# A two-layer graph network kernel: the second layer's destination projection and node update made per block of 128 nodes inside the edge loop

## The chip, the cores and the metric

The kernel runs on one core of one Trainium2 chip. The metric is the device time of one execution in microseconds (us); lower is better. Engines are named as in the profile: PE (TensorE), PEld (its weight loads), DVE (VectorE), ACT (ScalarE), POOL (GpSimd), SP (SyncE, which issues DMAs only).

## What is computed

12,500 nodes with 96 features, 400,000 edges sorted by destination. Two graph layers, each followed by a residual and a layer norm over the features. Cut to what matters here (the first layer's three batch norms are left out):

```
# layer 0: messages relu([x[src], x[dst], edge_feat] @ W_msg + b), batch norm, segment_sum over dst, + node_feat
h1 = layernorm(x + layer0(x))
# layer 1
e = concatenate([h1[src], h1[dst]])
e = relu(e @ Wm1 + bm1) @ Wm2 + bm2
e = e * drop_mask                            # in_edge_attr, 400000 x 96
m = segment_sum(e, dst)
out = layernorm(h1 + relu(concatenate([h1, m]) @ Wu1 + bu1) @ Wu2 + bu2)
```

## The kernel before

**Stages.** A start (projections of x for sources and destinations), the edge loop of layer 0, a middle stage, the edge loop of layer 1, and an end stage. Work on nodes goes in 20 chunks of 5 node columns (125 partitions x 480 numbers); work on edges goes in G = 125 groups of 3,200 edges, each of STEPS = 5 steps of 5 tiles of 128 edges.

**The middle stage** (`middle_chunk` on each engine, `project(2)` on PE). For each chunk it loads the sums of layer 0 (`load_sums`, tile `s_ch`), makes h1 (DVE, ACT: tile `xs`), stores it (`store_h1`, DRAM `h1_rows`), transposes it and makes three products: the source projection (tile `u_st`, stored by `store_u` to `source_rows1`), the destination projection, split in three bf16 parts (tile `v_st`, stored by `store_v` to `dest_rows1`), and the share of h1 in the node update (kept in `h_all`).

**The edge loop of layer 1.** POOL gathers the source rows of a tile with one indirect DMA: 25 of them per group, into five slots of `grows`, one per step. SP runs one group ahead (`refill(i)`): it loads the edge indices of a slot once PE has used the slot's rows (`rows_used`), and the factors of a slot once the messages of the step before are scaled (`P_out`). The destinations of a group lie within a window of 128 nodes, whose rows SP loads from `dest_rows1` (`load_window`, tile `win_ld`); DVE copies them to `win`. PE runs in program order, per step j of group i with n = 5i + j: `onehot_T(n+1)`, transposes of the one-hot tiles of the next step; `X1(n)`, the hidden layer of this step, which waits for the gathered rows; `E1(n-1)`, the second product of the step before; `S1(n-2)`, the sum over edges of the step before that. ACT copies the transposed one-hot tiles and applies the relu; DVE makes the one-hot tiles and multiplies by the factors (tile `hm`), which sends `P_out`. The sums of a group of edges (`seg_sb`) are stored to `sums1` by SP in the third quarter of a later group.

The address of a window depends on data: SP reads the first destination of the group from DRAM into a register (`value_load`) before the DMA.

**The end stage** (`end_chunk`). For each of 20 chunks: load the sums and h1, transpose, two products, residual, layer norm, store.

The order of the work is the order in which each engine's instructions are written; semaphores tie the engines. The loop on SP that the prediction speaks of:

```python
            def refill(i, store):
                first = first_of(i)
                sp.wait_ge(L1.win_ready, i)
                load_window(first)
                for j in range(STEPS):
                    sp.wait_ge(L1.rows_used, ONE + STEPS * (i - 1) + j + 1)
                    load_indices(1, i, j)
                    if j:
                        sp.wait_ge(P_out, ONE + STEPS * (i - 1) + j)
                        load_factors(i, j - 1)
                    if j == 3 and store:
                        store_sums(i - 2)
                sp.wait_ge(P_out, ONE + STEPS * i)
                load_factors(i, STEPS - 1)
```

Of the kernel before, what the change touches and what calls it, by code (L numbers as in the profile page):

```python
# [16 lines left out]
def build_gnn(nc, x, src, dst, edge4, factors, W_node, b_node, g_node, beta_node, W_edge, b_edge, g_edge,  # L17
# [51 lines left out]
    drows = [dram(f"dest_rows{k}", (NR, PARTS * C), BF16) for k in range(2)]  # L69
# [4 lines left out]
    drows_v = [t[0:N, :].rearrange("(p j) c -> p (j c)", j=NT) for t in drows]  # L74
# [5 lines left out]
    with ctx:  # L80
# [16 lines left out]
        base_i = sb("base_i", [1, G], I32)  # L97
        base_f = sb("base_f", [1, G])
        base_all = sb("base_all", [P, G])
        carry_all = sb("carry_all", [P, G + 1])  # L100
# [26 lines left out]
        acc_sq = sb("acc_sq", [P, STC])  # L127
# [8 lines left out]
        h_all = sb("h_all", [NP, NT * C])  # L136
# [4 lines left out]
        r1 = [sb(f"r1{b}", [NP, CHC]) for b in range(2)]  # L141
        s_ch = [sb(f"s_ch{b}", [NP, CH, C1]) for b in range(2)]
# [48 lines left out]
        first_out, zero_in, param_in, dst_in, xall_in = (sem(n) for n in ("first_out", "zero_in", "param_in", "dst_in", "xall_in"))  # L191
# [5 lines left out]
        vh_ready = [sem(f"vh_ready{k}") for k in range(2)]  # L197
        r1_ready = [sem(f"r1_ready{k}") for k in range(2)]
        mid_ready = [sem(f"mid_ready{k}") for k in range(2)]
        low_ready = [sem(f"low_ready{k}") for k in range(2)]  # L200
# [15 lines left out]
        class EdgeSems:  # L216
# [30 lines left out]

        gen_in = ((stored[0], stored[1], ea_in), (rows_in[0], rows_in[1], factors_in[0]))
# [4 lines left out]
        y_scaled, y_added, y_ready, z_summed = (sem(n) for n in ("y_scaled", "y_added", "y_ready", "z_summed"))  # L253
        h1_out = [sem(f"h1_out{b}") for b in range(2)]
        m_in = [sem(f"m_in{b}") for b in range(2)]
        h1_in = [sem(f"h1_in{b}") for b in range(2)]
        o_out = [sem(f"o_out{b}") for b in range(2)]
        f_T, f_mT, f_z, f_zr, f_zT, f_zT_sb, f_o, f_y = (sem("f_" + n) for n in ("T", "mT", "z", "zr", "zT", "zT_sb", "o", "y"))


        norm_bnd, norm_agg, norm_eps, norm_root, norm_inv, norm_scaled, norm_done = (
            sem("norm_" + n) for n in ("bnd", "agg", "eps", "root", "inv", "scaled", "done"))
# [15 lines left out]
        N_ZEROS = NCH + 1  # L278
        N_CONST = 9
        N_CONSTS = N_CONST + 5  # L280

# [55 lines left out]

        TILES = E // P
        V_STEPS, T_STEPS, S_STEPS = (19, 16), (5, 4), (2, 1)
        V_DST, V_SPREAD, V_HIDDEN, V_MESSAGE, V_SAME, V_TARGET = 1, 2, 6, 7, 8, 15  # L340
        T_DST = 1
        T_ATTR, T_HIDDEN, S_ATTR, S_HIDDEN = 2, 3, 1, 2
        T_TURNED, S_TURNED = 2, 1
        T_PRODUCT = (4, 3)
# [11 lines left out]
        def in_general(eng, k, body):  # L356

            eng.wait_ge(general_known, 1)
            needed = eng.value_load(general[0:1, 0:1], min_val=0, max_val=1)
            with eng.If(needed > 0):  # L360
                body[0]()
                with eng.Fori(0, TILES) as t:
                    body[1](t)

# [6 lines left out]
        def store_v(eng, k, c, i, b):  # L371

            eng.wait_ge(low_ready[k], c + 1)
            eng.dma_start(drows_v[k][:, bass.ds(c * PARTS * CHC, PARTS * CHC)],
                          v_st[b][:, :, :, :].rearrange("p a b c -> p (a b c)")).then_inc(v_out[b], 16)
# [5 lines left out]
        def _(sp):  # L381
# [32 lines left out]
            for k in range(2):  # L414
                sp.dma_start(drows[k][N:NR, :], zeros[:, 0:PARTS * C // 2].bitcast(BF16)).then_inc(zero_in, 16)
# [26 lines left out]
            with sp.Fori(FILL, FILL + NCH) as i:  # L442
# [5 lines left out]
                for k in range(2):  # L448
                    n = CH * WIDTH[k]
                    sp.dma_start(sums_v[k][:, bass.ds(c * n, n)], zeros[0:NP, 0:n]).then_inc(L[k].sums_out, 16)  # L450
            for k in range(2):
                sp.dma_start(sums[k][N:NR, :], zeros[:, 0:WIDTH[k]]).then_inc(L[k].sums_out, 16)
# [6 lines left out]
            def general_zero(k):  # L459

                sp.wait_ge(L[k].sums_out, 16 * (N_ZEROS + G))
# [3 lines left out]
                sp.wait_ge(L[k].sums_out, 16 * (N_ZEROS + G + NCH))  # L465
# [10 lines left out]

            def general_part(k):
                in_general(sp, k, (lambda: general_zero(k), lambda t: general_loads(k, t)))
# [24 lines left out]
            over_chunks(sp, middle_chunk, 3)  # L503


            def first_of(i):
                return sp.value_load(dst[bass.ds(i * GE, 1)].unsqueeze(0), min_val=0, max_val=N - 1)

            def load_window(first):
                sp.dma_start(win_ld[:, :], drows[1][bass.ds(first, P), :]).then_inc(L1.win_in, 16)  # L510
# [5 lines left out]
            def store_sums(i):  # L516
                first = first_of(i)
                sp.wait_ge(L1.seg_out, i + 2)
                sp.wait_ge(L1.sums_out, 16 * (N_ZEROS + i))
                sp.dma_start(sums[1][bass.ds(first, P), :], seg_sb[:, 0:C]).then_inc(L1.sums_out, 16)  # L520
# [4 lines left out]
            first = first_of(0)  # L525
            for b in range(2):
                sp.wait_ge(v_out[b], 16 * NCH)
            sp.wait_ge(zero_in, 32)
            load_window(first)
            def refill(i, store):  # L530

                first = first_of(i)
                sp.wait_ge(L1.win_ready, i)
                load_window(first)
                for j in range(STEPS):
# [12 lines left out]
            refill(1, False)  # L548
            with sp.Fori(2, G) as i:
                refill(i, True)  # L550
            first = first_of(0)
            sp.wait_ge(L1.win_ready, G)
            load_window(first)
            store_sums(G - 2)
            store_sums(G - 1)


            def load_m(c, b):
                sp.dma_start(xs[b][:, :], sums_v[1][:, bass.ds(c * CHC, CHC)]).then_inc(m_in[b], 16)

            def load_h1(c, b):
                sp.dma_start(y_ch[b][:, :], h1_v[:, bass.ds(c * CHC, CHC)]).then_inc(h1_in[b], 16)

            def store_out(c, i, b):
                sp.wait_ge(norm_done, NCH + c + 1)
                sp.dma_start(out_v[:, bass.ds(c * CHC, CHC)], u_st[b][0:NP, :]).then_inc(o_out[b], 16)

            def next_m(c, i, b):
                if not (isinstance(c, int) and c + 2 >= NCH):
                    sp.wait_ge(f_T, c + 1)  # L570
                    load_m(c + 2, b)

            def finish_chunk(c, i, b):
                store_out(c, i, b)
                if not (isinstance(c, int) and c + 2 >= NCH):
                    load_h1(c + 2, b)

            def last_chunk(*at):
# [1186 lines left out]
```

## Time and profile before

| | |
|---|---|
| median of 3 runs | 8299.12 us (8295.55 to 8299.68) |
| the profiled execution | 8299.28 us, span 8297.5 us |
| busy in the span | PE 6897.9 us (83%), DVE 3658.6 (44%), ACT 3341.9 (40%), POOL 5917.7 (71%) |
| gathers on POOL | L655, 6175 of them, 5844.2 us busy, 946 ns each |
| edge loop of layer 0 | POOL's first gather of it at 103.92 us, the last at 3934.38 us |
| middle stage | until POOL's first gather of layer 1 at 4227.47 us |
| edge loop of layer 1 | the last gather at 8127.53 us |
| end stage | until the end of the span, 8297.5 us |

The span is the time from the first to the last instruction; the execution's own time is 1.8 us longer. A POOL instruction counts as busy only while it issues its descriptors, so that an engine that does nothing but issue gathers shows less than 100%.

### The profile page before, as it was taken

The page shows a single profiled execution, that of the slowest core. Times are in us where ns is not written, and L with a number is a line of the kernel's source. Part 1 is how long each engine was busy: PE and PEld are TensorE (multiplying, and loading weights), DVE is VectorE, ACT ScalarE, POOL GpSimd, SP SyncE. Part 2 cuts the span into 40 slices and gives each one's busy share as a digit, 9 for nine tenths or more (in the row PEclk, how much of TensorE's full clock was granted, in tenths as well). Part 3 has the DMA queues.
Part 4 walks back from the last instruction along what each step waited for, and adds up shares of the span by engine and source line. Part 5 has one row for each costly group of instructions (what it writes and reads, how often), then busy time and mean ns, then how long its engine had stood idle before and what let it go on. Part 6 is the DMA issues. An engine that isn't in the chain of part 4 may idle for free.

```text
span 8297.5 us, 195868 instructions
## 1 busy us (share of the span) xinstructions
PE 6897.9 (83%) x67623; PEld 6573.3 (79%) x67623; DVE 3658.6 (44%) x8363; ACT 3341.9 (40%) x5438; POOL 5917.7 (71%) x6268
## 2 busy tenths in 40 slices
PE   7777789999999878777668888888888888887887
PEld 7655679999999877777568788787778888887876
DVE  2788977777777544444422222222222222222223
ACT  3577766666666544444322222222222222222223
POOL 7777777777777777777047777777777777777771
PEclk9999999999999877777579999999999999999997
DMA  5444345555555544444233333333333333333332
GB/s 150 133 108 111 98 128 153 153 153 153 153 152 154 134 124 124 125 124 124 76 84 83 83 84 82 84 83 83 84 83 83 83 84 83 83 83 84 82 84 83
DMA packets 799823, 890.48 MB, mean 107 GB/s; under 512 B 392270, under 2 KB 694782, under 8 KB 799782
## 3 DMA queue, kind: packets, MB, share of 16 engines
q0 software_dynamic: 200000, 307.60, 17.8%
q1 hardware_dynamic: 429220, 384.65, 16.0%
q10 hardware_dynamic: 170562, 197.71, 8.7%
q8 instruction: 22, 0.36, 0.0%
q14 instruction: 19, 0.16, 0.0%
HBM read 679.86 MB, written 209.45 MB: 107 GB/s over the span
## 4 chain that ended last, share of the span: by engine, by line
POOL 65%; issue 26%; DMA 6%; ACT 1%; PE 1%; DVE 1%; POOLq 1%; SPq 0%; ACTq 0%; DVEq 0%
POOL grows L655 64%; DMA grows<-source_rows,idx 2%; DMA dest_rows<-v_st 2%; DMA idx<-in_src 2%; POOL x_all L638 1%; DMA y_ch<-h_rows 1%; POOLq L646 0%; ACT xs L1261 0%; SPq L427 0%; ACT u_st L1261 0%; PE ps L693 0%; PE ps L991 0%; DVE r L1379 0%; POOLq L653 0%; ACT v_st L1041 0%
## 5 line engine op out<-in xcount | busy, mean ns | idle before, releaser
L655 POOL DMA_INDIRECT grows<-source_rows,idx x6175 | 5844.2, 946 | 2180.7 <-issue 1861.9
L811 PE MATMUL ps<-hm,onehot 128*128 128x97 f32 (+1 forms) x12500 | 1723.8, 288 | 220.3 <-ACT hm L1200 220.0
L811 PEld LDWEIGHTS ps<-hm,onehot 128*128 128x128 f32 x12500 | 1590.5, 202 | 237.4 <-ACT hm L1200 236.9
L921 PE MATMUL ps<-onehotT,win 128*96 128x128 bf16 x9375 | 1134.6, 234 | 699.7 <-DMA grows<-source_rows,idx 660.7
L921 PEld LDWEIGHTS ps<-onehotT,win 128*96 128x96 bf16 x9375 | 962.6, 135 | 775.3 <-issue 356.7
L1568 DVE TENSOR_TENSOR hm<-ps,pre 128x480 f32<-128x480 f32 x625 | 411.4, 658 | 2559.6 <-PE ps L931 2546.1
L923 PE MATMUL ps<-ident,grows 128*96 128x128 f32 x6250 | 1417.8, 312 | 0.0
L1159 ACT COPY onehotT<-ps 128x640 bf16<-128x640 bf16 x1252 | 858.7, 686 | 1251.0 <-PE ps L803 1226.3
L1500 DVE TENSOR_TENSOR onehot<-ps,rel 128x640 f32<-128x640 f32 x1254 | 1032.8, 824 | 342.5 <-PE ps L811 299.5
L1283 ACT ACTIVATE heT<-ps 96x640 f32<-96x640 f32 x625 | 437.5, 700 | 1835.6 <-PE ps L923 1827.8
L1129 ACT ACTIVATE heT<-ps,cols 96x640 f32<-96x640 f32 x1251 | 963.1, 790 | 207.7 <-DVE ea L1447 184.5
L829 PE MATMUL ps<-wc,heT 97*128 97x96 f32 x6250 | 876.6, 290 | 0.0
L923 PEld LDWEIGHTS ps<-ident,grows 128*96 128x96 f32 x6250 | 871.0, 182 | 0.0
L1200 ACT ACTIVATE hm<-pre 128x480 f32<-128x480 f32 x625 | 377.2, 604 | 1188.5 <-issue 875.2
L771 PE MATMUL ps<-eaT,we_blk 108*96 108x128 bf16 (+1 forms) x6255 | 773.2, 274 | 95.0 <-ACT heT L1129 92.6
L931 PE MATMUL ps<-wm,heT 97*128 97x96 f32 x6250 | 817.5, 280 | 0.0
L829 PEld LDWEIGHTS ps<-wc,heT 97*128 97x128 f32 x6250 | 799.5, 203 | 8.7
L931 PEld LDWEIGHTS ps<-wm,heT 97*128 97x128 f32 x6250 | 786.1, 200 | 0.0
L771 PEld LDWEIGHTS ps<-eaT,we_blk 108*96 108x96 bf16 (+1 forms) x6255 | 593.2, 161 | 204.2 <-ACT heT L1129 140.9
L803 PE MATMUL ps<-ident_b,onehot 128*128 128x128 bf16 x6260 | 580.7, 226 | 62.7 <-ACT eaT L1126 32.4
L1551 DVE TENSOR_TENSOR pre<-ps,pre 128x480 f32<-128x480 f32 x625 | 407.9, 653 | 462.6 <-PE ps L833 421.5
L803 PEld LDWEIGHTS ps<-ident_b,onehot 128*128 128x128 bf16 x6260 | 471.3, 106 | 90.4 <-issue 75.1
(171 smaller groups left out, 5855.5 us busy)
## 6 DMA issues: line engine op xcount, KB each, us to landing
pre<-gathered_queue ACTq DMA_DIRECT2D x625, 240.0 KB
pre<-in_edge_attr SPq DMA_DIRECT2D x625, 240.0 KB
gathered_queue<-grows SPq DMA_DIRECT2D x610, 240.0 KB
grows<-source_rows,idx POOLq DMA_INDIRECT x6175
idx<-in_src SPq DMA_DIRECT2D x1235, 2.5 KB
eas<-in_edge_attr ACTq DMA_DIRECT2D x251, 50.0 KB
source_rows<-u_st SPq DMA_DIRECT2D x40, 234.4 KB
win_ld<-dest_rows ACTq DMA_DIRECT2D x126, 72.0 KB
```

The lines of the kernel that those rows point to most:

```text
L655: pool.indirect_dma_start(out=grows[:, j, t * C:(t + 1) * C], out_offset=None, in_=srows[k], in_offset=bass.IndirectOffsetOnAxis(ap=idx[:, ...
L771: last = nc.tensor.matmul(in_bank(bank, t), we_blk[0:rows_, r, :], eaT[0:rows_, b, q * P:(q + 1) * P], start=True, stop=True)
L803: last = nc.tensor.transpose(flat_b[:, at:at + P], high[:, t * P:(t + 1) * P], ident_b[:, :])
L811: last = nc.tensor.matmul(ps[:, 6, 0:WIDTH[k]], onehot[:, j, t * P:(t + 1) * P], hm[:, j, t, 0:WIDTH[k]], start=False, stop=(j == STEPS - ...
L829: nc.tensor.matmul(ps[:, 2 + j % 2, t * C:(t + 1) * C], heT[:, j, t * P:(t + 1) * P], wc1[:, :], start=(t == 0), stop=False)
L921: nc.tensor.matmul(o, win[:, m * C:(m + 1) * C], onehotT[:, j, t * P:(t + 1) * P], start=(m == 0), stop=False)
L923: last = nc.tensor.matmul(o, grows[:, j, t * C:(t + 1) * C], ident[:, :], start=False, stop=True)
L931: last = nc.tensor.matmul(ps[:, 7, t * C:(t + 1) * C], heT[:, j, t * P:(t + 1) * P], wm2[:, :], start=True, stop=True)
L1129: return nc.scalar.activation(heT[0:C, j, :], flat[0:C, bank * BANK:bank * BANK + ST * P], ACT.Relu, bias=cols[:, BE:BE + 1])
L1159: nc.scalar.copy(onehotT[:, j, :], flat_b[:, 2 * bank * BANK:2 * bank * BANK + ST * P]).then_inc(s.T_copied, 1)
L1283: nc.scalar.activation(heT[0:C, j, :], flat[0:C, at:at + ST * P], ACT.Relu).then_inc(s.H_relu, 1)
L1500: nc.vector.tensor_tensor(onehot[:, j, :].rearrange("p (t w) -> p t w", w=P), iota_ps.unsqueeze(1).to_broadcast([P, ST, P]), rel[:, bass.d ...
```

## The change

The middle stage makes only the source projection of h1. `dest_rows1` and `sums1` are no longer filled (the DRAM tensors that hold them stay for a fallback). In the edge loop of layer 1, SP loads the 128 rows of h1 of a window (`h1_win`), and PE, ACT and DVE make the destination rows of the window from them, for the group after the one at hand. When the edges of a group are summed, the 128 nodes of its window get their update there: SP loads their rows of h1 (`h1_end`), PE makes two transposes, two products and a third, ACT and DVE the layer norm, and SP stores 128 rows of the output. Nodes that the next window holds too are carried along: `carry` becomes a shift matrix of 128 columns in place of one column. The end stage is gone. The bases of the windows are clipped once, at the start, written to DRAM (`window_bases`) and read from there by `value_load`. PSUM space is made by letting the two hidden tiles share a bank, so that the last tile of `X1` waits for the relu of the step before.

```diff
             sp.dma_start(relraw.rearrange("p (g t) -> p g t", t=TG), dst_v).then_inc(dst_in, 16)
-            for k in range(2):
-                sp.dma_start(drows[k][N:NR, :], zeros[:, 0:PARTS * C // 2].bitcast(BF16)).then_inc(zero_in, 16)
+            sp.wait_ge(base_clipped, 1)
+            sp.dma_start(bases.unsqueeze(0), base_c[:, :]).then_inc(bases_out, 16)
+            sp.wait_ge(bases_out, 16)
...
                 lagging(next_sums, 0, *at)
                 lagging(lambda *a: store_u(1, *a), 2, *at)
                 lagging(store_h1, 0, *at)
-                lagging(lambda *a: store_v(sp, 1, *a), 3, *at)
...
+            def base_of(i):
+                return sp.value_load(bases[bass.ds(i, 1)].unsqueeze(0), min_val=0, max_val=LAST_BASE)
+
+            def load_window(i):
+                base = base_of(i)
+                after(sp, v_T, i)
+                sp.dma_start(h1_win, h1_dram[bass.ds(base, P), :]).then_inc(L1.win_in, 16)
...
+            def load_end(e):
+                base = base_of(e)
+                after(sp, e_added, e)
+                sp.dma_start(h1_end, h1_dram[bass.ds(base, P), :]).then_inc(e_in, 16)
+
+            def store_end(e):
+                base = base_of(e)
+                sp.wait_ge(e_done, e + 1)
+                sp.dma_start(out[bass.ds(base, P), :], o_end).then_inc(e_out, 16)
...
-            def refill(i, store):
-
-                first = first_of(i)
-                sp.wait_ge(L1.win_ready, i)
-                load_window(first)
+            def refill(i, end, store):
+
                 for j in range(STEPS):
 
                     sp.wait_ge(L1.rows_used, ONE + STEPS * (i - 1) + j + 1)
...
-                    if j == 3 and store:
-                        store_sums(i - 2)
+                    if j == 1 and end:
+                        load_end(i - 2)
                 sp.wait_ge(P_out, ONE + STEPS * i)
                 load_factors(i, STEPS - 1)
+                if store:
+                    store_end(i - 3)
...
+            with sp.Fori(3, G - 1) as i:
+                refill(i, True, True)
+                load_window(i + 1)
...
-                    for m in ((0,), (1, 2), (0, 1, 2))[r]:
+                    for m in ((0,), (1, 2), (0,))[r]:
...
+            def end_T(e, ready, n):
+
+                pe.wait_ge(e_in, 16 + 16 * e)
+                pe.wait_ge(ready, n)
+                after(pe, e_added, e)
+                nc.tensor.transpose(ps[0:C, 5, 0:P], h1_end, ident[:, :])
+                nc.tensor.transpose(ps[0:C, 5, P:2 * P], seg_sb[:, 0:C], ident[:, :]).then_inc(e_T, 1)
+
+            def end_hidden(e):
+
+                pe.wait_ge(e_T_sb, e + 1)
+                nc.tensor.matmul(ps[0:C, 5, 2 * P:3 * P], proj_w[1][0:C1, 2 * C:3 * C], hT_end, start=True, stop=False)
+                nc.tensor.matmul(ps[0:C, 5, 2 * P:3 * P], wu1b[:, :], mT_end[0:C, :], start=False, stop=True).then_inc(e_z, 1)
+
+            def end_update(e):
+                pe.wait_ge(e_zr, e + 1)
+                nc.tensor.matmul(ps[:, 5, 3 * P:3 * P + C], zT_end, wu2[:, :], start=True, stop=True).then_inc(e_o, 1)
...
+            def window_T(i):
+
+                pe.wait_ge(s.win_in, 16 + 16 * i)
+                after(pe, e_added, i - 2)
+                nc.tensor.transpose(ps[0:C, 5, 0:P], h1_win, ident[:, :]).then_inc(v_T, 1)
+
+            def window_rows(i):
+
+                pe.wait_ge(v_T_sb, i + 1)
+                nc.tensor.matmul(ps[:, 5, P:P + C], hT_win, proj_w[1][0:C1, C:2 * C], start=True, stop=True).then_inc(v_done, 1)
...
+                    if j == 0 and not last:
+                        window_T(i + 1)
+                    if j == 1 and not last:
+                        window_rows(i + 1)
+                    if j == 2 and not last:
+                        pe.wait_ge(v_rest, i + 2)
+                    if j == 2 and ended:
+                        end_T(i - 1, s.seg_out, i + 1)
+                    if j == 3 and ended:
+                        end_hidden(i - 1)
+                    if j == 4 and ended:
+                        end_update(i - 1)
...
-            over_chunks(pe, end_chunk)
-            hidden_T(*LAST)
-            update(*LAST)
```

ACT gets six small instructions per group (the copies of the transposed windows, two of the three bf16 parts, the relu, the root and the scaling of the layer norm), DVE eight (two parts, the residual, the statistics and the scaling), all in the steps that follow PE's.

In the compiled order, this is what PE has in the loop of layer 1 from `E1` of step 0 to the one-hot transposes of step 1, before the change (a row names the line, the operation, what it writes and reads; `ps` is PSUM, `hm` the scaled messages, `heT` the hidden layer):

```order
L931 MATMUL ps<-wm,heT 128x96 [waits P_out,H_relu1]
L931 MATMUL ps<-wm,heT 128x96 x4
L811 MATMUL ps<-hm,onehot 128x96 [waits P_out]
L811 MATMUL ps<-hm,onehot 128x96 x4
L798 REGISTER_ALU
L803 MATMUL ps<-ident_b,onehot 128x128 [waits T_copied1,onehot_ready1]
```

and in the changed kernel (`h_all` at line 958 is `h1_win`):

```order
L986 MATMUL ps<-wm,heT 128x96 [waits P_out,H_relu1]
L986 MATMUL ps<-wm,heT 128x96 x4
L823 MATMUL ps<-hm,onehot 128x96 [waits P_out]
L823 MATMUL ps<-hm,onehot 128x96 x4
L956 ISA
L295 REGISTER_ALU [waits win_in1]
L958 MATMUL ps<-ident,h_all 96x128 [waits e_added]
L810 REGISTER_ALU
L815 MATMUL ps<-ident_b,onehot 128x128 [waits T_copied1,onehot_ready1]
```

A wait for the window's DMA (`win_in1`) stands between the last product of step 0 and everything of step 1. On SP before the change, this is the start of a turn of the loop, right behind the last factors of the turn before (`in_dst_ptr` is the register load of an address, `in_dst` that of the value):

```order
L507 TENSOR_LOAD in_dst_ptr
L507 ISA
L507 REGISTER_ALU
L507 TENSOR_LOAD in_dst
L507 ISA x2
L510 ISA [waits win_ready1]
L510 DMA win_ld<-dest_rows 128x288
```

In the changed kernel a turn ends so, from the last wait for `P_out` and the last factors on:

```order
L551 ISA [waits P_out]
L551 DMA pre<-in_edge_attr 128x480
L543 TENSOR_LOAD window_bases_ptr
L543 ISA
L543 REGISTER_ALU
L543 TENSOR_LOAD window_bases
L543 ISA x2
L562 ISA [waits e_done]
L562 DMA out_nodes<-h_all 128x96
```

and right behind that:

```order
L543 TENSOR_LOAD window_bases_ptr
L543 ISA
L543 REGISTER_ALU
L543 TENSOR_LOAD window_bases
L543 ISA x2
L548 ISA [waits v_T]
L548 DMA h_all<-h_rows 128x96
```

A second pair of register loads and the store of the output now stand between the last factors and the window's DMA.

## Rows read from the trace of the kernel before

**Rows 1.** The page, part 4: the chain that ended last, by engine.
```profile
POOL 65%; issue 26%; DMA 6%; ACT 1%; PE 1%; DVE 1%; POOLq 1%; SPq 0%; ACTq 0%; DVEq 0%
```

**Rows 2.** Groups by line, layer 1's loop, 4230 to 8130 us: busy, mean | idle, releaser.
```profile
L655 POOL DMA_INDIRECT grows<-source_rows,idx x3123 | 2947.0, 944 | 951.8 <-issue 949.1 <-DMA idx<-in_src 2.7
...
L921 PE MATMUL ps<-onehotT,win 128*96 128x128 bf16 x9360 | 1132.9, 234 | 698.5 <-DMA grows<-source_rows,idx 659.5 <-ACT onehotT L1159 39.0
```

**Rows 3.** Windows, the same stretch: busy of PE, PEld, DVE, ACT, POOL; clock; DMA.
```profile
4230.00:8130.00 3900.00, 3198.36 (x31430) 3122.25 (x31430) 985.35 (x1625) 870.01 (x1250) 2946.95 (x3123) 0.93 0.35 83
```

**Rows 4.** Timeline of PE in layer 1: start, us, what.
```profile
6018.92 1.25 PE L931 MATMUL ps<-wm,heT 97*128 97x96 f32 x10
6020.01 1.28 PE L811 MATMUL ps<-hm,onehot 128*128 128x96 f32 x10
6021.13 0.44 PE L803 MATMUL ps<-ident_b,onehot 128*128 128x128 bf16 x5
6021.40 0.33 PE L921 MATMUL ps<-onehotT,win 128*96 128x128 bf16 x3
...
6023.48 1.25 PE L931 MATMUL ps<-wm,heT 97*128 97x96 f32 x10
...
6025.69 0.44 PE L803 MATMUL ps<-ident_b,onehot 128*128 128x128 bf16 x5
```

**Rows 5.** Timeline of SP's DMA issues, the same stretch.
```profile
6006.42 0.33 SPq L513 DMA_DIRECT2D pre<-in_edge_attr  x1
6009.38 0.36 SPq L520 DMA_DIRECT2D sums<-seg_sb  x1
...
6021.13 0.33 SPq L513 DMA_DIRECT2D pre<-in_edge_attr  x1
```

**Rows 6.** Source line L507, the value_load: duration ns min/median/max.
```profile
L507 SPq TENSOR_LOAD <-in_dst_ptr x251: 1047/1234/1637, 4224.9 to 8116.8; - x126
L507 SPq TENSOR_LOAD <-in_dst x251: 621/631/955, 4226.4 to 8118.0; - x126
```

**Rows 7.** Timelines of SP and DVE, and the chain at the end.
```profile
4227.59 0.35 SPq L510 DMA_DIRECT2D win_ld<-dest_rows  x1
4229.97 0.26 DVE L1507 COPY win<-win_ld 128x288 bf16<-128x288 bf16 x1 [11.65 <-DMA win_ld<-dest_rows]
8138.41 1.55 DMA sums<-seg_sb
```

**Rows 8.** Timeline of PE where it had waited for a gather.
```profile
6015.25 0.55 PE L921 MATMUL ps<-onehotT,win 128*96 128x128 bf16 x3 [2.45 <-DMA grows<-source_rows,idx]
4248.49 0.53 PE L921 MATMUL ps<-onehotT,win 128*96 128x128 bf16 x3 [3.46 <-DMA grows<-source_rows,idx]
...
4252.50 1.90 PE L931 MATMUL ps<-wm,heT 97*128 97x96 f32 x10
```

**Rows 9.** The middle: SP's first and last source store, and the chain.
```profile
3978.89 0.27 SPq L392 DMA_DIRECT2D source_rows<-u_st  x1
4215.21 0.26 SPq L392 DMA_DIRECT2D source_rows<-u_st  x1
4110.04 8.03 DMA dest_rows<-v_st
```

**Rows 10.** Timeline of DVE at the first two chunks of the middle.
```profile
3959.89 0.66 DVE L1691 TENSOR_TENSOR y_ch<-s_ch,rows 125x480 f32<-125x480 f32 x1
...
3964.83 0.65 DVE L1691 TENSOR_TENSOR y_ch<-s_ch,rows 125x480 f32<-125x480 f32 x1
```

**Rows 11.** The end: DVE's last sums, SP's first and last output store.
```profile
8137.93 0.26 DVE L1529 COPY seg_sb<-ps 128x96 f32<-128x96 f32 x1 [1.58 <-PE ps L811]
8165.29 0.28 SPq L566 DMA_DIRECT2D out_nodes<-u_st  x1
8293.23 0.27 SPq L566 DMA_DIRECT2D out_nodes<-u_st  x1
```

**Rows 12.** The start: SP's DMA issues.
```profile
105.22 16.26 SPq L415 DMA_DIRECT2D dest_rows<-zeros  x2
121.84 5.60 SPq L427 DMA_DIRECT2D gathered_queue<-grows  x3
```

More of the change, by code:

```diff
@@ L141, in build_gnn @@
         r1 = [sb(f"r1{b}", [NP, CHC]) for b in range(2)]
+        h1_win, h1_end, y_end = (h_all[:, m * C:(m + 1) * C] for m in range(3))
+        o_end = h_all[:, 3 * C:4 * C]
+        hT_win, hT_end, mT_end, zT_end = (h_all[0:C1, 4 * C + m * P:4 * C + (m + 1) * P] for m in range(4))
+        hmT_end = h_all[0:C, 4 * C + P:4 * C + 3 * P]
+        rest_win = h_all[:, 11 * C:12 * C]
+        end_bn = h_all[:, 10 * C:10 * C + 6]
+        end_mv = h_all[:, 10 * C + 6:10 * C + 8]
+        end_rs = h_all[:, 10 * C + 8:10 * C + 9]
+        end_nb = h_all[:, 10 * C + 9:10 * C + 10]
         s_ch = [sb(f"s_ch{b}", [NP, CH, C1]) for b in range(2)]
@@ L568, in next_m @@
[L568 to L578, printed above, removed]
-                lagging(next_m, 0, *at)
-                lagging(finish_chunk, 2, *at)
-            for b in range(2):
-                sp.wait_ge(h1_out[b], 16 * (NCH // 2))
-                load_h1(b, b)
@@ L917, in X1 @@
                 pe.wait_ge(gathered[j], 16 * ST * (G - EARLY + 1) + 16 * ST * i)
-                for t in range(ST):
-                    o = in_bank(2 + 2 * (j % 2), t)
+                shared = 0 if j % 2 else ST - 1
+                for t in [t for t in range(ST) if t != shared] + [shared]:
+                    o = flat[0:C, hidden_at(j) + t * P:hidden_at(j) + (t + 1) * P]
+                    if t == shared and j:
+                        pe.wait_ge(s.H_relu, ONE + n)
                     for m in range(PARTS):
@@ L940, in _ @@
             pe.sem_inc(s.rows_used, ONE)
-            pe.wait_ge(low_ready[1], NCH)
-            pe.wait_ge(vh_ready[1], NCH)
+            pe.wait_ge(u_ready, 2 * NCH + NE)
+            window_T(0)
+            pe.wait_ge(s.seg_out, 1)
+            window_rows(0)
             onehot_T(s, 0, 0, 0)
             def layer1_group(i, first, last):
+                ended = not (isinstance(i, int) and i < 1)
                 for j in range(STEPS):
@@ L1093, in x_chunk @@
                         if r == 1:
-                            store_v(act, 0, *before)
+                            store_v(act, *before)
                 if r == 1:
@@ L1269, in middle_chunk, with layer1_group @@
                 lagging(lambda *a: norm_apply(0, *a, xs, h1_out), 0, *at)
-                lagging(lambda *a: middle_part(1, *a), 2, *at)
             over_chunks(act, middle_chunk, 2)
             s = L1
+            window_T_copy(0)
+            window_high(0)
+            window_mid(0)
             copy_onehot_T(s, 0, 0, 0)
-            with act.Fori(0, G) as i:
+            def layer1_group(i, first, last):
+                ended = not (isinstance(i, int) and i < 1)
+                normed = not (isinstance(i, int) and i < 2)
                 for j in range(STEPS):
@@ L1355, in _ @@
-            link(nc.vector.tensor_scalar(limit, limit, P - 1.0, None, ALU.min))
-            link(nc.vector.tensor_tensor(worst, worst, limit, ALU.is_gt))
-            link(nc.vector.scalar_tensor_tensor(worst, short, 0.0, worst, ALU.is_lt, ALU.add))
+            scratch = onehotT[:, :, :].rearrange("p s n -> p (s n)").bitcast(F32)
+            worst, other = (scratch[:, m * G:(m + 1) * G] for m in range(2))
+            moved = shift_all[:, 0:G - 1]
+            nc.vector.memset(kept_all[:, G - 1:G], 1.0)
```

462 lines of the change are left out of this document (254 added, 208 removed).

## The prediction

> **What bounds the kernel now.** I read the chain that ended last first: 65% of the span is POOL and 26% "issue", which is the time between POOL's instructions [rows 1]. The groups of layer 1's loop say why: 3,123 gathers take 2947.0 us with 949.1 us of issue between them, so one per 1.25 us and 31.25 us for the 25 of a group, and POOL waited only 2.7 us for indices [rows 2]. So POOL is never idle in the edge loops, and nothing that PE, ACT or DVE do there sets the time, as long as one group of theirs stays under 31.25 us. The same view has PE waiting 659.5 us for gathered rows, 5.3 us per group. That is the slack which the change is to live on.
>
> Outside the loops POOL has nothing to do: the middle, with SP's first source store at 3978.89 and its last at 4215.21 [rows 9], and the end, from DVE's last sums at 8137.93 to the end of the span [rows 11]. What is taken out there counts in full.
>
> The sum is made against the profiled execution, 8299.28 us with a span of 8297.5; the median of the runs, 8299.12, is the same within 0.2 us. About 0.2% (17 us) is what a measurement of this kernel can tell from no change.
>
> **The end stage goes.** From 8137.93, when the last sums leave PSUM, to 8297.5 are 159.6 us. In its place stands one block of 128 nodes: two transposes, a copy, two products, a relu, a product, residual and statistics, root, scaling and a store. That is about ten short instructions on changing engines and one landing; at 0.3 to 1.2 us for each hop plus 1.6 us for the store [rows 7] I take 15 us (10 to 22). Gain 145 us.
>
> **The middle gets shorter.** Nineteen chunks lie between the first and the last source store: 236.3 us, 12.4 us each [rows 9]. The chain in it is the store of `v_st`, 8.03 us to landing [rows 9], issued late in each turn, for which ACT waits before it empties the next products. That store goes, with two of three products, two casts and two subtractions. What is left moves three blocks of 234 KB per chunk (sums in, h1 and source rows out). The end stage moves three of the same size, and its 20 output stores come from 8165.29 to 8293.23, 6.73 us apart [rows 11]. DVE alone would allow 4.94 [rows 10]. I take the end stage's pace, since it is the same traffic on the same queue: 19 x (12.4 - 6.73) = 108 us, and 2 more for the two last `v_st` stores that SP no longer issues ahead of the indices. Gain 110 us (bounds 70 for a pace of 8.7, and 142 for DVE's).
>
> **The start.** SP used to be blocked 16.26 us by the zero rows behind the load of all destinations, and began to store gathered rows at 121.84 [rows 12]. Now it waits until that load has landed, DVE has clipped the bases and they have been stored. POOL has indices until 103.92 + 31.25 = 135.2 us. A few us of delay are hidden, a few more would not be. I take 3 us of loss (0 to 10).
>
> **The loop of layer 1, where the gain can be lost.** PE first, at full speed and with nothing to wait for: one step is from one `onehot_T` to the next, 6021.13 to 6025.69, 4.56 us [rows 4]. Five make 22.8, and the product with `carry` 0.2 (ten matrix instructions of `E1`, which are five products, take 6018.92 to 6020.01, so 0.22 each): 23.0 us.
>
> Added per group are seven products or transposes, at 0.22 each 1.5 us, and each starts behind a wait, so that its weights are not loaded ahead; I take 1.7 (1.4 to 2.2). They would fit into the slack.
>
> The order of the waits does not. PE's `window_T(i+1)` stands at the end of step 0 of group i and waits for the h1 rows of the next window. SP issues that DMA at the end of `refill(i)`, behind the wait for `P_out` of the last messages of group i-1. These are scaled by DVE only after `E1` of this same step 0. So PE starts, in each group, a chain that it then waits for. Its length: from the start of `E1` at 6018.92 to SP's issue of the last factors at 6021.13 it is 2.2 us [rows 4, 5], and in this time PE does `E1` and `S1` and arrives at the wait at the same 6021.13. Then SP reads the base of the store, two register loads with medians of 1234 and 631 ns [rows 6]; from a factors' issue over such a read to the next issue are 2.96 us (6006.42 to 6009.38 [rows 5]). Then it does it again for the window: another 2.96. Then the landing. The nearest rows are 2.38 us from a window's issue to DVE's copy, on a queue full of other loads, and 1.55 for a store of 128 rows of 384 bytes [rows 7]; h1's rows have 384 bytes too, and I take 1.9. PE stands still for 2.96 + 2.96 + 1.9 = 7.8 us (7.5 to 8.3). Queued behind that wait is all of step 1, so nothing of PE covers it; POOL goes on and fills its five slots, then it waits for indices, which come after PE has used a slot.
>
> The page "DMA: Bandwidth & Descriptors" of the Trainium skill (latency and other measured facts) puts the floor of a register load at about 600 ns. The second load of each pair agrees (631 ns); the first, which fetches the address, takes twice that in this trace. By the page's figure for all four the stall would be an estimated 6.5 us.
>
> A pause of PE has a second price. After it had waited 3.46 us, `X1` took from 4248.49 to 4252.50, 4.0 us, where it takes 6021.40 to 6023.48, 2.1, at full speed; after a wait of 2.45 us it took 6015.25 to 6018.92, 3.7 us [rows 4, 8]. So PE came back at the lower of its two clock levels (1.2 instead of 2.4 GHz) and lost 1.6 to 1.9 us in `X1`; in the first case `E1` ran long as well (1.90 busy for 1.25), 0.6 more. I take 2.0 us per stall (1.3 to 2.6). The mean granted clock of the loop is 0.93 now [rows 3], so such losses exist already, but in time that was slack.
>
> "TensorE: Matmul & The Clock Gate" of the Trainium skill (Part 1) says that the throttled state is the default and activity releases it; with that, each of the stalls would be paid twice. The rows agree, so it stands in the sum.
>
> A group of PE is then 23.0 + 1.7 + 7.8 + 2.0 = 34.5 us, against POOL's 31.25: PE becomes the bound, and POOL waits 3.25 us per group. Groups 1 to 123 have the stall (group 0 has its next window early, the last has none): 123 x 3.25 = 400 us.
>
> ACT and DVE get about 2 and 3 us per group on top of 870.0 and 985.4 us per 3,900 [rows 3], which is 7 and 8 of 31: nothing. The shared bank's wait in `X1` is for a relu that is done two products earlier: nothing, and with that cover gone it would be one instruction of ACT, 870.0 / 1250 = 0.7 us a step [rows 3].
>
> **Sum.** 8299.3 - 145 - 110 + 3 + 400 = 8447 us, 1.8% slower. What decides is the group's time: 252 us of gain over 123 groups are 2.05 us, so the kernel is faster below 33.3 us per group and slower above. The low end of every term gives 23.0 + 1.4 + 7.5 + 1.3 = 33.2, 240 us and 8287; the high end 23.0 + 2.2 + 8.3 + 2.6 = 36.1, 597 us and 8644.
>
> **Rivals.**
> PE is the bound as above: 8447, chance 0.77. For it: the chain is a matter of order, and each piece of it has a row.
>
> POOL stays the bound (0.09). It has two to three steps of rows gathered ahead when PE comes back, and PE catches up 1.7 us per step (6.25 - 4.56). It decides at a stall of 31.25 - 23.0 - 1.7 - 2.0 = 4.5 us: if the window's DMA is on its way before PE asks, because the register loads overlap or SP passes them faster, the loop keeps its 31.25 and the time is 8299.3 - 252 = 8047. Against it: SP's queue is in order, and the wait for `P_out` stands ahead of both loads. The sole slack that I can find is that 4.5.
>
> PE is the bound by a little (0.08): all four register loads take the 631 ns of the shorter kind [rows 6], which is 1.2 us less, and PE's clock loses 0.2 less. At 33.1 us the loop costs 123 x 1.85 = 228 us and the time is 8275. The floor in that page of the Trainium skill, named above, would give this case.
>
> A second stall joins (0.06): `end_T` in step 2 waits for `h1_end`, which SP issues only after the window, the indices and one more pair of register loads. At 2.0 us more of waiting and 0.3 of clock a group is 34.5 + 2.3 = 36.8 us, and the time is 8447 + 123 x 2.3 = 8730.
>
> In each of these the middle may fall short by 40 us, if its pace is not that of the end stage.
>
> **Numbers.** Slower by over 0.2% needs over 8316: nearly all of the first case and the last, 0.82. Within 0.2%: 0.04, from the first two cases' edges. Faster: 0.14, the second case and most of the third. The range for 8 in 10 takes in the first case with the bounds of its terms and the upper part of the third: 8280 to 8620.
>
> **What the profile after would show.** POOL's group: waits for indices of some 3 us per group in the loop where there were none; PE: a wait of about 7.8 us for `h1_win` once per group and hardly any for gathered rows; the granted clock of the loop under 0.93; SP: 2.96 us from the last factors to the output store and as much to the window. The middle: source stores 6.7 us apart. The end: some 15 us after PE's last sum. I am wrong if the waits for `h1_win` are under 5 us, or if PE still waits for gathers.

## The result, and the profile after

The changed kernel takes 8356.46 us (median of 4 runs, 8352.11 to 8359.09), the kernel before 8298.56 on the same chip: ratio 1.007 (95% interval 1.0052 to 1.0087), 58 us slower. The forecast was 148 us slower, so the kernel became slower by the mechanism that was told, and the size missed by more than half. The profiled execution (8357.62 us, span 8355.9) is used for the split.

Layer 1's loop, groups by line (busy, mean | idle before, what ended it). It answers to [rows 2]:

```profile
L667 POOL DMA_INDIRECT grows<-source_rows,idx x3122 | 2946.3, 944 | 1292.7 <-issue 903.9 <-DMA idx<-in_src 388.8
L976 PE MATMUL ps<-onehotT,win 128*96 128x128 bf16 x9343 | 1153.2, 238 | 6.8 <-DMA grows<-source_rows,idx 6.0 <-ACT onehotT L1178 0.9
L958 PE MATMUL ps<-ident,h_all 128*96 128x128 f32 x124 | 55.1, 444 | 912.8 <-DMA h_all<-h_rows 912.8
```

PE's 659.5 us of waiting for gathered rows are 6.0 now; in their place stand 912.8 us for the rows of h1 of the next window, 7.4 us per group. POOL, which had waited 2.7 us for indices, waits 388.8, nearly all of it in 117 pauses of 3.2 us, one at the start of each of the groups 8 to 124 (counted from 0). The chain that ended last has changed hands, from POOL 65% [rows 1] to:

```profile
PE 38%; POOL 30%; issue 14%; DMA 9%; SPq 8%; DVE 1%; POOLq 0%; ACT 0%; DVEq 0%; ACTq 0%
```

The windows' row of the loop (busy of PE, PEld, DVE, ACT, POOL; clock; DMA) has a granted clock of 0.85 where [rows 3] has 0.93:

```profile
4090.00:8330.00 4240.00, 3316.95 (x32707) 3283.82 (x32708) 1157.72 (x2605) 1036.65 (x2111) 2946.34 (x3122) 0.85 0.30 77
```

SP's DMA issues at the end of one turn (start, us, what). From the last factors to the store of the output are 2.97 us, from there to the window's load 2.76:

```profile
6002.33 0.33 SPq L551 DMA_DIRECT2D pre<-in_edge_attr  x1
6005.30 0.35 SPq L562 DMA_DIRECT2D out_nodes<-h_all  x1
6008.06 0.33 SPq L548 DMA_DIRECT2D h_all<-h_rows  x1
```

And PE at the same place. `S1` of step 0 starts at 6001.21, the transpose of the window at 6010.17, 2.11 us after the issue of its load. Behind the pause X1 of step 1 takes from 6010.94 to 6014.81, 3.87 us, at the lower clock level (the granted clock is 0.50, as the windows' row behind these shows); the next X1, from 6017.52 on, has the 0.33 us per three matrix instructions of full speed:

```profile
6001.21 1.28 PE L823 MATMUL ps<-hm,onehot 128*128 128x96 f32 x10
6010.17 0.45 PE L958 MATMUL ps<-ident,h_all 128*96 128x128 f32 x1 [7.68 <-DMA h_all<-h_rows]
6010.41 0.74 PE L815 MATMUL ps<-ident_b,onehot 128*128 128x128 bf16 x5
6010.94 0.53 PE L976 MATMUL ps<-onehotT,win 128*96 128x128 bf16 x3
...
6014.81 1.25 PE L986 MATMUL ps<-wm,heT 97*128 97x96 f32 x10
...
6017.52 0.33 PE L976 MATMUL ps<-onehotT,win 128*96 128x128 bf16 x3
```

```profile
6010.17:6014.50 4.33, 4.33 (x30) 4.25 (x30) 0.00 (x0) 0.95 (x3) 2.36 (x3) 0.50 0.07 17
```

The register loads of the bases are as long as before [rows 6]:

```profile
L543 SPq TENSOR_LOAD <-window_bases x375: 442/637/928, 4084.6 to 8347.5; - x188
L543 SPq TENSOR_LOAD <-window_bases_ptr x363: 1022/1226/1640, 4173.9 to 8292.7; - x182
```

The stages show on POOL: its first gather of layer 0, the last before the middle, the first behind it, and the last of all:

```profile
103.20 0.94 POOL L667 DMA_INDIRECT grows<-source_rows,idx  x1 [0.30 <-issue]
...
3933.48 0.94 POOL L667 DMA_INDIRECT grows<-source_rows,idx  x1 [0.30 <-issue]
4086.42 0.94 POOL L667 DMA_INDIRECT grows<-source_rows,idx  x1 [152.00 <-DMA idx<-in_src]
...
8327.96 0.94 POOL L667 DMA_INDIRECT grows<-source_rows,idx  x1 [0.30 <-issue]
```

In the middle, SP's first and last source store and DVE at two chunks answer to [rows 9, 10]. 104.06 us lie between the first store and the twentieth, 5.48 us per chunk; in the steady part they are 5.77 apart:

```profile
3975.42 0.27 SPq L418 DMA_DIRECT2D source_rows<-u_st  x1
...
4079.48 0.26 SPq L418 DMA_DIRECT2D source_rows<-u_st  x1
```

```profile
4020.77 0.66 DVE L1817 TENSOR_TENSOR y_ch<-s_ch,rows 125x480 f32<-125x480 f32 x1 [0.63 <-DMA s_ch<-sums]
...
4026.53 0.66 DVE L1817 TENSOR_TENSOR y_ch<-s_ch,rows 125x480 f32<-125x480 f32 x1 [0.64 <-DMA s_ch<-sums]
```

The end, from DVE's last sums to the last store, answers to [rows 11]:

```profile
8346.36 0.26 DVE L1606 COPY seg_sb<-ps 128x96 f32<-128x96 f32 x1
...
8351.17 0.47 ACT L1296 ACTIVATE h_all<-h_all 128x96 f32<-128x96 f32 x1 [0.48 <-DVE h_all L1668]
8351.80 0.35 SPq L562 DMA_DIRECT2D out_nodes<-h_all  x1
```

From these rows, against the same places of the kernel before:

| part | before | after | difference | forecast |
|---|---|---|---|---|
| start and layer 0's loop, to the last gather | 3934.38 | 3933.48 | -0.9 | +3 |
| middle, last gather to first | 293.1 | 152.9 | -140.2 | -110 |
| layer 1's loop, first to last gather | 3900.1 | 4241.5 | +341.5 | |
| last gather to DVE's last sums | 10.4 | 18.4 | +8.0 | |
| both together | | | +349.5 | +400 |
| last sums to the end | 159.6 | 9.5 | -150.0 | -145 |
| sum | | | +58.4 | +148 |

### The profile page after: what moved, and what is told of

The parts are those of the page before. It is cut to its first block, busy times and chain, and to the rows that moved or that the text cites. A ratio compares the mean times of both kernels' runs of the same rounds, so it can differ in the third digit from the quotient of the medians.

```text
span 8355.9 us, 200244 instructions
## 1 busy us (share of the span) xinstructions
PE 6806.4 (81%) x67998; PEld 6534.1 (78%) x67998; DVE 3767.8 (45%) x9009; ACT 3410.6 (41%) x6092; POOL 5918.6 (71%) x6267
## 4 chain that ended last, share of the span: by engine, by line
PE 38%; POOL 30%; issue 14%; DMA 9%; SPq 8%; DVE 1%; POOLq 0%; ACT 0%; DVEq 0%; ACTq 0%
POOL grows L667 29%; PE ps L978 11%; PE ps L986 8%; PE ps L976 7%; PE ps L823 7%; SPq L543 6%; DMA h_all<-h_rows 3%; DMA grows<-source_rows,idx 3%; PE ps L815 2%; DMA idx<-in_src 2%; DVE hm L1645 1%; POOL x_all L650 1%; DMA s_ch<-sums 1%; PE ps L958 1%; SPq L562 1%
## 5 line engine op out<-in xcount | busy, mean ns | idle before, releaser
L823 PE MATMUL ps<-hm,onehot 128*128 128x97 f32 (+1 forms) x12500 | 1701.7, 285 | 241.7 <-ACT hm L1219 241.3
L823 PEld LDWEIGHTS ps<-hm,onehot 128*128 128x128 f32 x12500 | 1567.5, 200 | 260.3 <-ACT hm L1219 258.0
L978 PE MATMUL ps<-ident,grows 128*96 128x128 f32 x6250 | 1442.3, 317 | 0.0
L976 PE MATMUL ps<-onehotT,win 128*96 128x128 bf16 x9375 | 1156.6, 238 | 6.8 <-DMA grows<-source_rows,idx 6.0
L976 PEld LDWEIGHTS ps<-onehotT,win 128*96 128x96 bf16 x9375 | 1002.2, 139 | 12.6 <-issue 6.5
L978 PEld LDWEIGHTS ps<-ident,grows 128*96 128x96 f32 x6250 | 895.3, 187 | 0.0
L958 PE MATMUL ps<-ident,h_all 128*96 128x128 f32 x125 | 55.5, 444 | 922.9 <-DMA h_all<-h_rows 922.9
L986 PE MATMUL ps<-wm,heT 97*128 97x96 f32 x6250 | 785.2, 273 | 0.0
L986 PEld LDWEIGHTS ps<-wm,heT 97*128 97x128 f32 x6250 | 753.7, 193 | 0.0
L815 PE MATMUL ps<-ident_b,onehot 128*128 128x128 bf16 x6260 | 609.0, 233 | 59.4 <-ACT eaT L1145 53.1
```

The source lines that it names most:

```text
L815: last = nc.tensor.transpose(flat_b[:, at:at + P], high[:, t * P:(t + 1) * P], ident_b[:, :])
L823: last = nc.tensor.matmul(ps[:, 6, 0:WIDTH[k]], onehot[:, j, t * P:(t + 1) * P], hm[:, j, t, 0:WIDTH[k]], start=False, stop=(j == STEPS - ...
L976: nc.tensor.matmul(o, win[:, m * C:(m + 1) * C], onehotT[:, j, t * P:(t + 1) * P], start=(m == 0), stop=False)
L978: last = nc.tensor.matmul(o, grows[:, j, t * C:(t + 1) * C], ident[:, :], start=False, stop=True)
L986: last = nc.tensor.matmul(ps[:, 7, t * C:(t + 1) * C], heT[:, j, t * P:(t + 1) * P], wm2[:, :], start=True, stop=True)
```

## The experiments

**The theory.** PE asks for the window's rows in step 0, and SP issues their load only behind the last wait for `P_out` of the same step and two pairs of register loads. PE's own part of a group is 26.7 to 26.8 us (34.13 less 7.4), 24.7 of it at full speed by the prediction's terms and the rest from the lower clock behind the pause. **The first rival:** SP's queue is simply too full. Its register loads make the indices late, POOL starves on that, and PE's wait is the mirror. **The second rival:** PE's added instructions and its lower clock are what costs, wherever the wait stands. All ratios below are to the kernel before on the same chip; times "scaled" are the ratio times 8298.6, so that they stand beside 8357.

**Experiment 1: the window's load in the middle of SP's turn.**

```diff
                     if j == 1 and end:
                         load_end(i - 2)
+                    if j == 2 and window:
+                        load_window(i + 1)
...
                 refill(i, True, True)
-                load_window(i + 1)
...
-            refill(G - 1, True, True)
+            refill(G - 1, True, True, False)
```

> Only SP's order changes: the window of the next group is loaded in the middle of the turn (behind the third index load) instead of at its end. Theory (order of waits): the rows are there when PE asks, the wait for h1_win of 7.4 us per group falls to about 0, PE's group to 24.7 us plus waits for gathers, POOL is the bound again with 31.2 us, and the 118 groups that took 34.1 us lose 2.9 each: 8357 - 340 = about 8017 us. Rival 1 (SP's queue is too full: the indices are late because of the register loads, and PE's wait only mirrors it): the same register loads stand in the same turn, so the group stays near 34 us and the time near 8357. Rival 2 (PE's own added work and its lower clock): the wait moves from h1_win elsewhere, the group stays over 33 us, over 8230 us.

Measured: 8011.69 us, ratio 0.9657 (0.9641 to 0.9673), scaled 8014. The same groups, for the whole of the loop:

```profile
L975 PE MATMUL ps<-onehotT,win 128*96 128x128 bf16 x9345 | 1114.7, 232 | 582.4 <-DMA grows<-source_rows,idx 572.5 <-ACT onehotT L1177 7.2
L957 PE MATMUL ps<-ident,h_all 128*96 128x128 f32 x125 | 39.4, 315 | 9.7 <-DMA h_all<-h_rows 9.7
```

The wait for h1 is 9.7 us in all of 125 groups, PE waits for gathers again (572.5 us), and no gather in the loop starts late. The same instructions stand in the same queue, two steps of the turn earlier. Both rivals fall: SP is not too full, and PE's added work fits.

**Experiment 2: the window's load ahead of the output's store.**

```diff
                 load_factors(i, STEPS - 1)
+                if window:
+                    load_window(i + 1)
                 if store:
                     store_end(i - 3)
...
                 refill(i, True, True)
-                load_window(i + 1)
```

> Only SP's order changes: behind the last factors of a turn the window's load comes first and the output's store second. Theory: one pair of register loads and a store leave the chain, 2.97 us; the wait for h1_win falls from 7.4 to 4.4 us and PE's group from 34.1 to 31.1 us or less, just at POOL's 31.2: 8017 to 8040 us. Rival 1 (SP's queue too full): the queue holds the same instructions, the time stays near 8357.

Measured: 8011.19 us, ratio 0.9656 (0.964 to 0.9673), scaled 8013: all of the gain again, from a swap of two lines. But here the wait is not gone:

```profile
L666 POOL DMA_INDIRECT grows<-source_rows,idx x3124 | 2955.4, 946 | 1103.9 <-issue 932.5 <-DMA idx<-in_src 171.4
L957 PE MATMUL ps<-ident,h_all 128*96 128x128 f32 x125 | 55.0, 440 | 581.6 <-DMA h_all<-h_rows 581.6
```

PE still stands 581.6 us, 4.7 per group, and it costs nothing, since its group then fits POOL's 31.2 us (151.6 of POOL's 171.4 are its one wait in the middle, whose end lies in the stretch; in the loop no gather of it starts late). The price of a pause is zero up to 31.2 us per group and full beyond. The prediction had this point at a stall of 4.5 us; here 4.7 was still free.

**Experiment 3: the use of the window later, SP as it was.**

```diff
                     X1(n, i, j)
+                    if j == 1 and not last:
+                        window_T(i + 1)
                     if not (first and j == 0):
...
-                    if j == 0 and not last:
-                        window_T(i + 1)
```

> SP is left as it is; PE's transpose of the next window moves from the end of step 0 to behind the one-hot transposes and X1 of step 1, which is 2.4 to 2.7 us of work. Theory: these cover part of the chain, the wait falls from 7.4 to 4.9 us, PE's group to 31.4 to 31.7 us: 8040 to 8080 us. Rival 1 (SP's queue too full): nothing changes on SP, near 8357.

Measured: 8225.27 us, ratio 0.9915 (0.9898 to 0.9931), scaled 8228. The wait fell as expected, to 617.3 us or 5.0 per group:

```profile
L958 PE MATMUL ps<-ident,h_all 128*96 128x128 f32 x124 | 54.6, 440 | 617.3 <-DMA h_all<-h_rows 617.3
```

but the time fell by only 130 us where 280 or more had been expected. The group is 33.05 us (spacing of the transposes), so PE's own part has grown from 26.8 to 28.1. PE's timeline shows where:

```profile
6016.30 0.45 PE L958 MATMUL ps<-ident,h_all 128*96 128x128 f32 x1 [5.12 <-DMA h_all<-h_rows]
6016.54 2.31 PE L986 MATMUL ps<-wm,heT 97*128 97x96 f32 x10
6018.64 2.34 PE L823 MATMUL ps<-hm,onehot 128*128 128x96 f32 x10
6020.77 0.64 PE L963 MATMUL ps<-proj_w,h_all 97*128 97x96 f32 x2
...
6021.73 0.53 PE L976 MATMUL ps<-onehotT,win 128*96 128x128 bf16 x3
```

Here `E1` and `S1` come first behind the pause and take 2.3 us each where they take 1.25 and 1.28 at full speed, and X1 behind them still starts at the lower level. The granted clock is 0.50 for 8.2 us behind this pause, where it was so for 4.3 in the changed kernel's group above:

```profile
6016.30:6024.45 8.15, 8.15 (x46) 8.11 (x47) 1.91 (x4) 1.79 (x5) 5.15 (x6) 0.50 0.30 69
```

The expectation had kept the clock's price at 2.0 us whatever comes behind the pause; over all groups it is 3.4 here (28.1 - 24.7).

**Experiment 4: one more pair of register loads ahead of the window's load.**

```diff
             def load_window(i):
+                base_of(i)
                 base = base_of(i)
```

> One more pair of register loads (the same base read twice) ahead of the window's load, per group. Theory: the chain is longer by a pair, 2.3 to 2.7 us, all of it in the wait for h1_win (9.7 to 10.1 us), the group 36.5 to 36.8 us and the time 8357 + 118 x 2.5 = about 8650 us. If the loads overlapped one another or SP had time to spare there, it would be under 8450. If a longer pause also costs more of PE's clock, PE's own part of the group grows beyond 26.7 us.

Measured: 8595.89 us, ratio 1.0362 (1.0344 to 1.0379), scaled 8599.

```profile
L959 PE MATMUL ps<-ident,h_all 128*96 128x128 f32 x123 | 54.5, 443 | 1165.1 <-DMA h_all<-h_rows 1165.1
```

The wait is 9.5 us per group, 2.1 more, and the group 36.18 us against 34.13, also 2.05 more: beyond the point at which PE is the bound the chain on SP is paid one for one, and a longer pause costs no more of the clock. The pair is 2.05 us by itself, which the two loads' medians nearly make up (1.23 + 0.64 = 1.87); the 2.76 to 2.97 from issue to issue hold the issue of a DMA too. I had taken the larger figure, so 8599 for the expected 8650.

**Experiment 5: PE's pause filled with work.** In each group from the second on 30 products of the identity with itself stand ahead of the wait; the transpose writes over their result.

```diff
             def window_T(i):
 
+                after(pe, e_added, i - 2)
+                if not (isinstance(i, int) and i < 2):
+                    for _ in range(30):
+                        nc.tensor.matmul(ps[:, 5, 0:P], ident[:, :], ident[:, :], start=True, stop=True)
                 pe.wait_ge(s.win_in, 16 + 16 * i)
-                after(pe, e_added, i - 2)
```

> The changed kernel with PE's pause filled: ahead of the wait for h1_win, PE makes 30 products of the identity with itself (fp32, 128 x 128) in each group from the second on, whose result the transpose behind them writes over. By the 0.22 us of its kind they take 6.6 us, less than the 7.4 us of the wait. Theory (the pause is paid twice, once in the wait and once in the lower clock behind it): the wait shrinks to about 1 us, the arrival of the rows is as before, and X1 of step 1 goes from 3.4 us back to 1.8; the group 34.1 - 1.9 = 32.2 us, the time 8357 - 118 x 1.9 = about 8130 us. Rival (the long X1 comes from something else, as the new window's tiles or the weights): X1 stays at 3.4 us and the time at 8357.

Measured: 8106.37 us, ratio 0.9754 (0.9738 to 0.9771), scaled 8094. The windows' row of its loop:

```profile
4100.00:8070.00 3970.00, 3886.57 (x39964) 3846.57 (x39964) 1149.75 (x2588) 1032.01 (x2103) 2932.43 (x3108) 1.00 0.35 82
```

and the group that had waited:

```profile
L961 PE MATMUL ps<-ident,h_all 128*96 128x128 f32 x124 | 39.0, 314 | 76.8 <-DMA h_all<-h_rows 76.8
```

More work on the engine that is the bound made the kernel 3% faster than the changed one. The granted clock is 1.00 (it was 0.85), the time from the first to the last of X1's 15 products with the window rows falls from 3.41 to 1.77 us, and the group is 32.02 us for 34.13. So 2.1 us per group were the clock's price, against 2.0 in the prediction. The full-speed 24.7 us of the theory come out too: 32.02 less the 30 products at 0.22 each and 0.6 of waiting are 24.8. The rule of "TensorE: Matmul & The Clock Gate" in the Trainium skill (Part 1), that the throttled state is the default and activity releases it, agrees with this run.

**Experiment 6: the same filling in the kernel of experiment 3**, with 20 products.

> The kernel with the transpose behind X1 of step 1 (group 33.05 us, wait 5.1 us, PE's own part 27.9 us), with 20 such products (4.4 us) ahead of its wait. Theory: of the 27.9 us 3.2 are the lower clock behind the pause (24.7 at full speed); filled, the group would be 29.8 to 30.5 us, below POOL's 31.2: about 8012 us. Rival (the added 1.2 us against the changed kernel is a new wait, of S1 for the scaled messages or of the product for ACT's copy): these waits stay, the group is 31.0 to 31.8 us, 8012 to 8090 us, and they show up in the rows behind the transpose.

Measured: 8023.43 us, ratio 0.9654 (0.9638 to 0.967), scaled 8011. POOL's wait for indices is gone from the loop and PE waits for gathers:

```profile
L667 POOL DMA_INDIRECT grows<-source_rows,idx x3100 | 2925.0, 944 | 944.9 <-issue 937.6 <-DMA idx<-in_src 7.3
L979 PE MATMUL ps<-onehotT,win 128*96 128x128 bf16 x9303 | 1053.5, 223 | 179.6 <-DMA grows<-source_rows,idx 177.1 <-ACT onehotT L1181 0.8 <-issue 0.2
```

No wait of `S1` or of the product appeared behind the transpose, so the 1.3 us of experiment 3 were the clock's as well. Why the lower level holds longer there, these runs don't tell: the pause's place, its length and what follows it all changed at once.

**Experiment 7: the middle's store of the destination rows alone.** This is the kernel before with that store cut to one partition of 125; the windows of layer 1 read layer 0's rows in place of the ones that are no longer stored.

```diff
-            eng.dma_start(drows_v[k][:, bass.ds(c * PARTS * CHC, PARTS * CHC)],
-                          v_st[b][:, :, :, :].rearrange("p a b c -> p (a b c)")).then_inc(v_out[b], 16)
+            m = (NP, 1)[k]
+            eng.dma_start(drows_v[k][0:m, bass.ds(c * PARTS * CHC, PARTS * CHC)],
+                          v_st[b][0:m, :, :, :].rearrange("p a b c -> p (a b c)")).then_inc(v_out[b], 16)
...
-                sp.dma_start(win_ld[:, :], drows[1][bass.ds(first, P), :]).then_inc(L1.win_in, 16)
+                sp.dma_start(win_ld[:, :], drows[0][bass.ds(first, P), :]).then_inc(L1.win_in, 16)
```

> The kernel before, with the middle's store of the destination rows cut to one of 125 partitions (the windows of layer 1 read layer 0's rows in their place); the three products, casts and subtractions stay. Theory (the middle was bound by the chain through this store, 8.03 us to landing): the pace of 12.4 us per chunk falls to 8 us or less, the time by 80 to 100 us, to about 8205. Rival (the added work on PE at its lower clock, ACT and DVE is the bound): the pace stays at 10 us or more and the gain is under 40 us. What is left to the changed kernel's pace of 5.3 us is then the work.

Measured: 8231.28 us, ratio 0.9902 (0.9885 to 0.9918), 81 us less. SP's first and last source store:

```profile
3986.46 0.28 SPq L393 DMA_DIRECT2D source_rows<-u_st  x1
...
4148.53 0.26 SPq L393 DMA_DIRECT2D source_rows<-u_st  x1
```

The pace is 8.53 us per chunk (12.4 before). The store was the larger part of what the change took out of the middle's pace, 3.9 us of 7.0. The expectation's limit of 8 us was a little low, and its 5.3 for the changed kernel is 5.48. What holds the pace at 8.5 is the expectation's rival, as a second limit. The chain in this run goes through PE alone and ACT's copy between its groups, and the granted clock of the middle is 0.50:

```profile
4061.85 1.06 PE ps L678 x5
...
4063.94 6.58 PE ps L694 x30
```

Those 30 matrix instructions are the three products of a chunk; in the changed kernel 10 are left. The casts and the subtractions are not in this chain.

## Why the prediction was off in size

Two terms of its sum failed: the price of the loop (400 us, measured 349.5) and the gain of the middle (110 us, measured 140).

**The bound and the slack: right.** POOL gives 31.21 us per group as long as one group of PE stays below it, and PE's slack is a sharp limit: 31.2 or less per group is free (experiments 1, 2, 6), above it each microsecond counts (experiment 4). The 31.25 of the prediction are 25 times a rounded 1.25 us.

**The order of the waits: right.** The stall stands where it was said, and moving either end of the chain moves it. Its size was 7.8 and came out as 7.4: the second pair with its issue took 2.76, not 2.96, and PE came to its wait 0.16 us after the issue of the factors, not with it (6010.17 less 7.68 is 6002.49, for 6002.33). The estimate of 6.5 us from the floor of about 600 ns in "DMA: Bandwidth & Descriptors" of the Trainium skill (latency and other measured facts) was further off, since the load of the address takes 1.23 us here; the measurement decides.

**The clock: right,** 2.0 against 2.1 (experiment 5). So PE's group was 34.5 in the forecast and 34.13 in fact. The rival of a second stall did not join: the transposes of `end_T` waited 0.3 us for `h1_end` in the whole loop. ACT and DVE got 1.3 and 1.4 us per group on top (the forecast had 2 and 3), and neither holds PE up.

**The loop's sum: mis-sized.** "Groups 1 to 123 have the stall (...): 123 x 3.25 = 400 us." It was 349.5. 0.33 us per group (34.13 - 31.21 = 2.92, not 3.25) are 41 of the 51 us. The rest is the count: PE has the stall from group 1 on, but POOL first waits in group 8 and in 117 groups in all, since the rows gathered ahead last until then. What PE owes from the first groups is paid partly at the end: the last gather is now 8.0 us farther from the last sums.

**The middle: mis-sized.** "I take the end stage's pace, since it is the same traffic on the same queue." That was 6.73 us per chunk; the middle runs at 5.48. 19 x (12.44 - 5.48) are 132 us for the forecast's 108, and the ways into and out of the stores are 8 us shorter where 2 were forecast: 140 us were gained and not 110. The chains of the two stages show what the premise left out. Each turns around one load, with two chunks to a turn. In the middle of the changed kernel SP issues it once DVE has used the sums that lay in its buffer:

```profile
4022.27 1.25 DVE y_ch L1821 x5
...
4023.69 8.60 DMA s_ch<-sums
...
4032.31 0.67 DVE y_ch L1817
...
4035.22 8.58 DMA s_ch<-sums
```

In the end stage of the kernel before, SP issues it behind the store of an output, which ACT's last step releases:

```profile
8204.88 7.78 DMA y_ch<-h_rows
8212.68 0.67 DVE y_ch L1718
...
8218.52 0.29 SPq L566
8219.03 7.46 DMA y_ch<-h_rows
```

The landing is much alike, 8.6 and 7.5 to 7.8 us, so the traffic was no bad guess. What differs is the work from a landing to the next issue: 2.9 us of DVE in the middle (a turn of 11.53 us, 5.77 per chunk), but 6.4 us of DVE, ACT and the output's store at the end (14.15 and 13.83 us in the two turns from 8204.88 on, about 7.0 per chunk). DVE's own 4.94 was not reached either: it waits 0.6 us per chunk for the sums. So neither pace that the forecast set beside each other, the end stage's or DVE's, is the limit here; that 140 us lie close to DVE's bound of 142 is chance, since 8 of them are not of the pace. The pace had to be read from the chain that stays behind when the store goes.

**The start and the end:** within 4 and 5 us (-0.9 for +3, -150 for -145).

Together the loop was taken 51 us too dear, the middle 30 too cheap in gain, and start and end 9: 90 us, on a net effect of 58. The forecast was the difference of two sums of 250 to 400 us, each right within 15%; that was not enough for the size. The sign held by a margin and not by much: the gains of 291 us are 2.37 us over 123 groups, and the loop lost 2.84. Both large misses went the same way, towards a gain, so they added up and did not cancel. The measured time lies inside the stated range.

**What would have made it a gain.** With the stall gone the same change is 3.4% faster than the kernel before: 8011 us by experiment 1 or 2, the fastest version here without idle products. That is nearly the 291 us of start, middle and end.

## What to carry to other kernels

When a change adds a transfer that an engine waits for in its program order, follow the issuing queue back from it: which wait stands ahead, and does the engine that will stand still release that very wait in the same step? Where it does, the whole chain is paid in each turn; issuing the transfer a few lines earlier cost nothing here. Slack in a pipeline is a threshold: compare the sum of stall, clock loss and work with the bound's period, and expect all or nothing around it. A pace is borrowed from another stage only when the work between a landing and the next issue is the same too, and not the traffic alone. Where the forecast is a difference of large terms, the range has to be built from errors of each term, not of the net.

## What the runs showed of the hardware that I had not expected

Idle products made the kernel faster: 30 fp32 products of 128 x 128 in a pause of 7.4 us raised the granted clock of the loop from 0.85 to 1.00 and took 2.1 us off a group of 34.13. And the price of a pause is no constant: 2.1 us in the changed kernel and 3.4 in experiment 3, though that pause was shorter (5.0 us for 7.4). In the two groups shown the granted clock stayed at 0.50 for 4.3 us and for 8.2 us behind the pause. Whether the order of the products or something else decides this is not shown.
